# The second batch's token loads, issued by ScalarE in the prologue instead of by SyncE

**Trace summary.** One profiled execution on the slowest core, in us unless ns is written; L12 is line 12 of the kernel. 1 busy time (PEld: TensorE's weight loads), 2 busy tenths in 40 slices (PEclk: granted clock), 3 DMA queues, 4 the chain that ended last, 5 costly groups with the idle time before them and its releaser, 6 DMA issues.

```text
span 215.0 us, 4240 instructions; the slowest of 8 cores (212.7 to 215.0 us)
## 1 busy us (share of the span) xinstructions
PE 191.2 (89%) x1564; PEld 130.0 (60%) x1564; DVE 141.7 (66%) x325; ACT 122.3 (57%) x263; POOL 63.5 (30%) x77
## 2 busy tenths in 40 slices
PE   7769877797998899998999999999998999999990
PEld 2447563484544444554768564487847756999870
DVE  3586965758669669789755988964773450356355
ACT  4336271669789979658474476566537679104010
POOL 2074877464787873640000001000000110011003
PEclk9979996589999999999999999999999999999996
DMA  6835545530050371167500000000000010000102
GB/s 165 186 116 168 107 114 185 164 95 6 5 146 0 98 183 65 34 194 180 93 4 0 2 5 0 0 5 2 0 5 0 3 48 3 0 0 12 41 0 98
DMA packets 16216, 13.60 MB, mean 63 GB/s; under 512 B 3666, under 2 KB 14867, under 8 KB 16131
## 3 DMA queue, kind: packets, MB, share of 16 engines
q1 hardware_dynamic: 16004, 12.88, 22.7%
q0 software_dynamic: 192, 0.46, 0.7%
HBM read 5.86 MB, written 1.05 MB: 32 GB/s over the span
## 4 chain that ended last, share of the span: by engine, by line
PE 53%; DVE 14%; ACT 11%; issue 7%; SPq 7%; DMA 5%; POOL 1%; DVEq 0%; ACTq 0%
PE work L1092 21%; PE ps_o L1092 12%; PE ps_s L1092 10%; PE ps_m L1092 8%; DVE mx L833 5%; ACT pr L596 5%; SPq L385 4%; DMA trig<-sinT 3%; ACT turning L589 3%; DMA x<-encT 2%; SPq L410 2%; DVE x L910 1%; DVE xraw L961 1%; ACT parts L589 1%; ACT yT L589 1%
## 5 line engine op out<-in xcount | busy, mean ns | idle before, releaser
L833 DVE TENSOR_REDUCE mx<-ps_m 128x1 f32<-128x512 f32 x128 | 84.8, 685 | 32.9 <-PE ps_m L1092 31.5
L596 ACT ACTIVATE pr<-ps_s 128x512 f32<-128x512 f32 x128 | 74.6, 600 | 40.2 <-PE ps_s L1092 39.3
L1092 PE MATMUL ps_m<-ks,qs 96*128 96x512 bf16 x128 | 50.8, 399 | 3.9 <-DVE mx L833 3.8
L1092 PE MATMUL ps_s<-qs,ks 98*128 98x256 bf16 x256 | 49.4, 276 | 4.1 <-ACT pr L596 3.8
L533 POOL TENSOR_TENSOR rstd<-ve,mhalf 128x1 f32<-128x1 f32 x16 | 8.5, 548 | 110.4 <-DVE ve L905 110.4
L1092 PEld LDWEIGHTS ps_s<-qs,ks 98*128 98x128 bf16 x256 | 17.9, 98 | 23.6 <-ACT pr L596 11.5
L1092 PE MATMUL ps_o<-pr,vs 128*17 128x256 f32 x512 | 30.7, 380 | 0.0
L1092 PE MATMUL work<-xt,wqkv 128*128 128x512 f32 (+1 forms) x60 | 22.0, 455 | 3.2 <-POOL wqkv L496 3.2
L1092 PEld LDWEIGHTS ps_o<-pr,vs 128*17 128x17 f32 x512 | 13.4, 97 | 14.0 <-issue 4.4
L1092 PEld LDWEIGHTS ps_m<-ks,qs 96*128 96x128 bf16 x128 | 12.7, 99 | 13.5 <-DVE mx L833 9.9
L589 ACT ACTIVATE parts<-turning 128x512 bf16<-128x512 f32 (+1 forms) x20 | 10.9, 546 | 14.0 <-POOL turning L524 6.5
(11 more groups left out here) (133 smaller groups left out, 245.3 us busy)
## 6 DMA issues: line engine op xcount, KB each, us to landing
ks<-parts SPq DMA_DIRECT2D x22, 128.0 KB, 2.4
qs<-parts SPq DMA_DIRECT2D x12, 128.0 KB, 2.4
qs<-parts SPq DMA_DIRECT2D x21, 64.0 KB, 2.0
xraw<-xT SPq DMA_DIRECT2D x4, 256.0 KB, 4.3
x<-x SPq DMA_DIRECT2D x1, 1024.0 KB, 7.5
out<-x SPq DMA_DIRECT2D x4, 256.0 KB, 2.2
turning<-wup SPq DMA_DIRECT2D x1, 520.0 KB
x<-decT SPq DMA_DIRECT2D x1, 512.0 KB, 6.5
```

The costliest lines, as they stand in the source:

```text
L596: nc.scalar.activation(pr[:, i % PR_RING, k % 2, 2 * (k // 2):2 * (k // 2) + 2, :], ps_s[:, k % 2, :, :], ACT.Exp, scale=float(HD) ** -0.5 ...
L833: nc.vector.tensor_reduce(mx[:, h // HC, k % 2, h % HC:h % HC + 1], ps_m[:, k % 2, :], AX_X, ALU.max).then_inc(mx_st, 1)
L1092: return nc.tensor.matmul(dst, lhsT, rhs, start=first, stop=last, skip_group_check=True)
```

**Starting point.**

| | before |
|---|---|
| median of 3 executions | 216.9 us (216.08 to 218.08) |
| the profiled execution's own time | 216.81 us |
| its span on the slowest core (cores 212.7 to 215.0) | 215.0 us |
| PE busy | 191.2 us (89%) |
| DVE busy | 141.7 us (66%) |
| ACT busy | 122.3 us (57%) |
| POOL busy | 63.5 us (30%) |
| granted TensorE clock, mean of a core | 0.96 |
| DVE `mx` idle for PE `ps_m` | 31.5 us |
| ACT `pr` idle for PE `ps_s` | 39.3 us |

**Computes.**

```python
q, k, v = x @ w_q.T, x @ w_k.T, x @ w_v.T          # (b, s, 16, 16)
q, k = rope(q), rope(k)
att = softmax(q k^T / 4)
x = layernorm(x + (att v) @ w_o.T)
h = relu(x @ W_enc[n] + b_enc[n])                   # 8 adapters
losses = mean((h @ W_dec[n] + b_dec[n] - x) ** 2)
a = connected_idx[argmin(losses)]
mid = relu(x @ W_down[a] + b_down[a])
x = layernorm(x + x @ W_base + b_base + mid @ W_up[a] + b_up[a])
```

**Patch.** The two loads of the second batch's tokens are taken out of SyncE's program, where they stood between the stacks of piece 2 and the row of ones. ScalarE issues them in the prologue, between the split of the value weights (`high_weight(0)`) and the high part of piece 1. In the steps, ScalarE's first copy into `xt` for the second batch now waits for the projections of pieces 4 and 5, where it waited for that of piece 5.

```diff
+        def load_x(eng, b, c):
+            eng.dma_start(xraw[:, c, :], xT[b, tok(c), :]).then_inc(x_in[b][c], 16)
+
...
         @block.sync
         def _(sp):
-            def load_x(b, c):
-                sp.dma_start(xraw[:, c, :], xT[b, tok(c), :]).then_inc(x_in[b][c], 16)
-
...
             for c in range(EC):
-                load_x(0, c)
+                load_x(sp, 0, c)
...
             for m in DVE_ROPE:
                 stack(sp, m, [t for t in ROWS if t not in POOL_ROWS.get(m, ())], stack_in)
 
-            for c in range(EC):
-                sp.wait_ge(xlo_st[0], c + 1)
-                load_x(1, c)
             sp.wait_ge(one_st, 1)
...
             def high_x(b):
                 if b:
 
-                    read_out(act, ("qk", POOL_ROPE[2]))
+                    for m in POOL_ROPE[1:3]:
+                        read_out(act, ("qk", m))
...
             high_weight(0)
+            for c in range(EC):
+                act.wait_ge(xlo_st[0], c + 1)
+                load_x(act, 1, c)
             high_part(1)
```

**After the run.** New time over old: 0.9951, so close to no change.

The changed kernel took 216.19 us (median of 20 executions, 215.26 to 217.25), the kernel before 217.42 us in 20 executions beside it. The ratio is 0.9951 with a 95% interval of 0.9929 to 0.9972: faster by about 1.1 us. The forecast of 214.2 us for a kernel at 216.9 us meant 2.7 us.

The account below looks back on a forecast made before the run. It took SyncE's order of work, not TensorE or bytes, as the bound: 3.51 us off SyncE gives 3.1 us at the split, less 0.5 for the maxima, 2.6 us to the end: 214.2 us, 212.4 to 216.8 in 8 of 10 cases.

Parts of the forecast that it names:

- The direction and its reason: Second batch's token loads hold SyncE, delaying the encoder load, ScalarE's split and TensorE's projection; faster by over 1% given 0.56.
- the first term of the sum: On SyncE, 3.51 us of token loads go; the encoder split starts 3.1 us earlier, the second batch's projection 2.6 us.
- The second wait at that place: At the second batch's projection, VectorE's maxima then set the pace and keep about 0.5 us of the 3.1 us.
- So I expect this to reach the end: Behind the projection, waits run through TensorE, ScalarE and VectorE in fixed order, so the 2.6 us should reach the end.
- ScalarE's part: On ScalarE, the two issues, some 0.6 us each, fit into 1.99 us idle before 15.45 us, DMA engines 30% busy.
- The strongest way to the other side: Issues hold ScalarE 2.88 us or first stacks are delayed; steps about 1.5 us late, with lost clock near 218.5 us.

**Why the prediction was wrong.**

**The direction and its reason held.** The forecast said that the two token loads hold SyncE, that the encoder load is issued late behind them and that ScalarE then waits for the weights, with TensorE's projection behind it. The changed kernel was faster, 216.19 against 217.42 us, ratio 0.9951 (0.9929 to 0.9972). The main cause of this, as far as the runs go, is that SyncE is no longer held: with two unread loads put back on SyncE at the old place, and the real ones left early on ScalarE, the kernel took 216.83 us, ratio 0.9983 (0.9961 to 1.0005). By the point values two thirds of the gain went with that hold alone; the two intervals overlap, so that share is not sharp, and a part for the tokens' being there earlier isn't excluded.

**The step that failed first is the first term of the sum**: "the change takes the 3.51 us off SyncE", and from it 2.6 us at the projection. It was read from one core, the slowest one of one execution, and taken for the kernel. On the other seven cores of that trace the same two loads held SyncE 1.07 us five times, 1.86 and 2.16 us. The wait for the encoder weights, 2.83 us in the row that was used, was 0 to 2.31 us on them. On the five cores with 1.07 us there was little to win: their stacks of the second keys (the copies of the rotated keys' parts) started 10.27 to 10.36 us behind ScalarE's first copy of piece 1, and after the change 10.1 us, when their data is ready; on core 5 they moved from 12.73 to 10.11 us. For core 5 itself the sum was good: counted from that copy, its projection moved from 24.96 to 22.45 us, 2.5 us. The average of the eight cores moved from 23.41 to 22.65 us, 0.8 us, and the latest of them from 24.96 to 22.95 us, 2.0 us.

**The second wait at that place.** The forecast let VectorE's maxima keep 0.5 us behind the removed wait. They did set the pace from there on, which bounds the gain on all cores: in the two traces none starts the projection before 22.45 us. In the changed kernel, with the encoder load moved further ahead as well, no core waited for the weights any more, three waited 0.65 to 0.71 us for the stacks of the second keys instead, and the time stayed at a ratio of 0.9953 (0.9936 to 0.9970). These stacks, which the forecast treated as a step on the way to the encoder load, are a limit of their own: in the kernel before with the encoder load put ahead of them, the encoder wait went and TensorE waited 0.68 to 3.54 us for the stacks, and the kernel was slower, ratio 1.0082.

**"So I expect this to reach the end" is the second step that failed**, on a stretch that the forecast put at nothing. On core 5 the gain was still 2.57 us where the first 32 value products start (TensorE's products of exponentials and values), and 1.11 us where they end: they took 1.92 us before and 3.38 us after, at the lower clock. The latest of the eight cores ended them 40.62 us behind ScalarE's first copy of piece 1 before and 39.54 us after, 1.1 us apart, as much as the measured gain, in one traced execution of each kernel. From there on the step held: each core took 159.2 to 159.8 us more to its end, in both traces.

In the changed kernel four cores had the lower clock there, 3.20 to 3.38 us for what takes 1.92 us, and all four ended at 39.2 to 39.5 us, the other four at 38.7 to 39.1 us. In the kernel before two had it (3.40 and 3.60 us), but those with the latest end did not. With 11 extra matmuls that fill TensorE's idle time just ahead, all cores took 1.92 us, and the changed kernel took 215.47 us, ratio 0.9913; in the kernel before the same matmuls gave 0.9994. This supports the reading that the fallen clock kept about 0.4%, some 0.8 us, of what the change earned; the intervals of these two runs (0.9882 to 0.9944, and 0.9963 to 1.0025) do not overlap, but that of the first overlaps the changed kernel's slightly. Added to the 1.1 us, these 0.8 us leave, as an estimate, another 0.8 us of the forecast's 2.7 for the first term.

What makes the clock fall stays open. In the changed kernel it fell on the four cores whose first exponentials came earliest (26.8 to 27.1 us behind that copy, the others 27.6 to 27.7), and in the kernel before on the two earliest (26.7 and 27.0 us). But an early arrival is not the rule: without the token loads two cores at 27.7 us had the low clock too; with the encoder load first in the changed kernel a core at 26.9 us did not; and with it first in the kernel before, four cores at 29.1 to 29.9 us had it. Nor does the busy time just ahead tell the cases apart: on core 5 TensorE was busy 1.08 of 2 us there both before, where the clock stayed at 1.00, and after, where it fell to 0.50.

The Trainium skill says in "TensorE: Matmul & The Clock Gate", Part 1: "the default state is throttled, and activity releases the throttle". The changed kernel with the extra matmuls agrees: on core 5 TensorE was busy 1.84 of 2 us ahead of the value products and the clock stayed at 1.00, and they took 1.92 us on all eight cores.

**ScalarE's part held.** The forecast let the two issues fall into the 1.99 us in which ScalarE is idle, on DMA engines that are 30% busy. They took 0.39 and 0.44 us, the idle time was 1.99 us after as before, and without the loads altogether the kernel took the same time, ratio 0.9953 (0.9926 to 0.9980). The strongest way to the other side, an issue that holds ScalarE 2.88 us or late first stacks at 218.5 us, did not come.

On the issues this agrees with the Trainium skill, "DMA: Bandwidth & Descriptors", under "Issuing engines are not separate DMA queues": DMAs issued by different engines run on the same DMA engines, and another issuer saves only the time on the sequencer. The section calls that time usually small relative to the DMA itself; here it was 1.07 to 3.51 us of SyncE for two loads, where a load of the tokens took 3.2 to 5.1 us to land (core 5 before), and it stood in the way.

**What to carry to other kernels.**

Before a duration from the slowest core's page goes into a sum, read the same row on all cores: a hold that was 3.51 us on one core and 1.07 us on five others brought 1.1 us, not the 2.7 us read from the one core. Ask too whether the transfers behind the moved one could have started any sooner: on five of eight cores they gained 0.2 to 0.3 us, as their data wasn't ready. Where a wait ends within a microsecond of another one, price its removal against the next one at that place, here the maxima and the stacks. And where a step moves earlier towards a stretch in which TensorE idles for another engine, look at the granted clock behind that stretch on every core: here 11 filler matmuls took the ratio from 0.9951 to 0.9913 in the changed kernel, and did nothing measurable in the kernel before.

**What the runs showed of the hardware.**

The same two issues of 256 KB on one queue held SyncE 1.07 us on one core and 3.51 us on another of the same execution, each time behind the stacks that it had issued in the microseconds before; in the traced execution of the kernel before with extra matmuls it was 1.07 to 3.39 us. On ScalarE's queue, which had nothing else in it, the same loads took 0.39 and 0.44 us. That a queue with transfers outstanding makes an issue long fits these rows, but no run tested it by itself.

The halved clock costs the first 32 value products 1.3 to 1.7 us (3.20 to 3.60 against 1.92 us). It came and went with the same work ahead of it: on core 5 TensorE was busy 1.40 and then 1.08 us in the two stretches of 2 us ahead of the value products both before, at a clock of 1.00, and after, where it fell to 0.50. In the changed kernel's trace the four cores that had it had started them 0.6 to 1.3 us sooner than the other four, and ended them 0.1 to 0.9 us later.
